# First layer of a decoder: the front of one group woven step by step with the rest of the group before

## What was changed

The front of a group (A and B) becomes `early`, and the rest of it (C, attention, D's gate, with the routing of the group before) becomes `behind`. On each engine `woven` lays them in one fixed order: 18 rounds, each with one step of either half group's front of group g+1, then two steps of the rest of group g. The attention goes from 8 units of 800 columns to 16 steps of 400, and turns (transposes) lie two steps behind the scores, values three. The front keeps PSUM banks 0 to 3, the rest banks 4 to 7. The front has buffers of its own (`xnX`, `hTX`, `qTX`, `pTX`), laid over the place of the third expert's weights, which are therefore loaded after the last front. The attention's output goes from PSUM to a tile `oT` by ScalarE. Front and rest have scratch of their own for the norms, and the loads of x, ctxT and ctxk for the next group are each issued as soon as their own buffer is free. TensorE's side:

```diff
+ROUNDS, STEPS = 18, 19
...
+def woven(x0, x1, y):
+    for _ in range(ROUNDS):
+        for st in (x0, x1, y, y):
+            next(st)
...
+        ahead_ = experts[:, 2 * W0:3 * W0]
+        xnX = ahead_[0:S, 0:NB * D].rearrange("p (b n) -> p b n", b=NB)
...
             with e.Fori(0, NG - 1) as g:
+                W(e, "A_xb", g, 1, 1)
+                e.dma_start(xin[:], x_d[g + 1]).then_inc(ld["x"].sem, 16)
+                W(e, "B_s", g, 1, 1)
+                e.dma_start(ctxT[:], ctxT_d[g + 1]).then_inc(ld["ctxT"].sem, 16)
                 W(e, "B_oTp", g, 1, 1)
-                load_group(g + 1)
+                e.dma_start(ctxk, ctx_d[g + 1]).then_inc(ld["ctxk"].sem, 16)
...
+            def attend(g):
+                def scores(m):
+                    b, c, q = step_of(m)
+                    W(e, "C_bd", g, m // 2 + 1)
+                    if m >= 2:
+                        W(e, "C_sub", g, m - 1)
+                    o = bank(4 + m % 2, S, 4 * S)
...
+                def turn(m):
+                    W(e, "C_e", g, m + 1)
+                    if m >= 1:
+                        W(e, "C_pT", g, m)
...
+                def values(m):
+                    b, c, q = step_of(m)
+                    W(e, "C_pT", g, m + 1)
+                    W(e, "C_vs", g, b + 1)
...
+                for n in range(STEPS):
+                    if n < 16:
+                        scores(n)
+                    if 2 <= n <= 17:
+                        turn(n - 2)
+                    if n >= 3:
+                        values(n - 3)
+                    yield
+
+            def behind(g, routed):
+                yield
+                if routed:
+                    ahead(g - 1)
+                yield
+                for h in range(2):
+                    turn_pe(e, "C_", g, h, "hTp", 4 + 2 * h, xn, ("C_xn", 1))
+                    yield
+                for h in range(2):
+                    W(e, "C_hT", g, 1, h)
+                    if h == 1 and routed:
+                        e.wait_ge(r_placed.sem, r_placed.at(g - 1))
+                    proj_pe(e, h, wv("C_v", DC), hT, 5 + 2 * h, "C_vp")
+                    projT_pe(e, h, wv("C_k", DC), hT, 4 + 2 * h, "C_kTp")
+                    yield
...
+                yield from attend(g)
...
-            in_turn(before_c(0, 0), before_c(0, 1))
-            from_c(0)
-            with e.Fori(1, NG) as g:
-                in_turn(before_c(g, 0), before_c(g, 1), ahead(g - 1))
-                from_c(g)
-            list(ahead(NG - 1))
+            in_turn(early(0, 0), early(0, 1))
+            woven(early(1, 0), early(1, 1), behind(0, False))
+            with e.Fori(1, NG - 1) as g:
+                woven(early(g + 1, 0), early(g + 1, 1), behind(g, True))
+            list(behind(NG - 1, True))
+            ahead(NG - 1)
```

More of the change, by code:

```diff
@@ L313, in decoder @@
         bq4 = smt(2, P)
[L314 removed]
+        assert sm_o[0] <= 1408
         ld = {n: sig("ld_" + n) for n in ("wt", "rows", "cst", "picks", "wq", "x", "ctxT", "ctxk", "ctxT3", "e1", "out", "fill")}
[L318 removed]
+        ld_e0 = [sig("ld_e0_first")] * 2 + [sig(f"ld_e0_{i}") for i in range(2, E0)]
         ld_xt = [sig(f"ld_xt_{i}") for i in range(NXT)]
@@ L345, in stage, with halves @@
                 names[prefix + n] = sig(prefix + n, per)
-        def halves(name, per, phase1, phase3=""):
-            sem = ctx.enter_context(nc.semaphore(name))
+        def halves(name, per, phase1, phase3="", sem_name=None):
+            sem = ctx.enter_context(nc.semaphore(sem_name or name))
             base = 0
@@ L369, in decoder @@
             halves(n, 1, stages1, stages3)
-        for n in ("in_p", "in", "ss", "rn", "q", "shn", "shTp", "shT", "angp", "ang", "trig", "comb", "phi",
-                  "phiTp", "phiT", "lg"):
+        for n, stages1 in (("mv", "CD"), ("rstd", "CD"), ("xn", "CD"), ("hTp", "CD"), ("hT", "CD"), ("out", "C"),
+                           ("xb", "C"), ("qTp", "C"), ("qT", "C")):
+            halves(n, 1, stages1, "", "late_" + n)
+        f_twins = {"in_p": ("s", 32), "in": ("nm", 32), "q": ("e", 32), "shTp": ("pTp", 32), "ang": ("pT", 32),
+                   "angp": ("av", 32), "trig": ("o", 4), "ss": ("rs", 1), "shT": ("kh", 8), "phiTp": ("kvp", 20),
+                   "phi": ("kv", 12), "comb": ("stp", 8), "phiT": ("sta", 4), "shn": ("std", 4)}
+        for n, (f, per) in f_twins.items():
+            sem = ctx.enter_context(nc.semaphore(f"A_{n}_F_{f}"))
+            names["A_" + n] = Signal(sem, 2, 0, 2)
+            names["F_" + f] = Signal(sem, per, 2 * NG)
+        for n in ("rn", "lg"):
             sem_name = "A" + n
@@ L378, in decoder @@
                 names[f"{stage_}_{n}"] = names.pop(f"{stage_}_AB{n}")
-        for n in ("kqTp", "kqT", "qbkp", "s"):
+        for n in ("kqTp", "kqT", "qbkp", "qbk", "s"):
             sem_name = "B" + n
@@ L388, in decoder @@
         names["E_v"] = Signal(names["E_p"].sem, 6, 4, 2)
[L389 to L392, removed]
+        for n, per1, per3 in (("bd", 8, 8), ("vs", 4, 4), ("s", 16, 8), ("sub", 16, 8), ("e", 16, 8), ("pTp", 16, 8),
+                              ("pT", 16, 8), ("av", 16, 8), ("rs", 2, 1)):
+            shared(n, per1, per3, "C", "E")
+        stage("C_", {"oT": 2})
+        stage("F_", {"pad": 1, "ql": 2, "kl": 8})
         stage("G_", {"h": 9, "act": 9, "hid": 9, "o": 9, "acc": 1, "top": 1, "gTp": 1, "gT": 1})
@@ L646, in self_pool, with step_of, quad @@
                     send(u)
+        def step_of(m):
+            b, r = divmod(m, 4)
+            return b, r // 2, r % 2
+        def quad(buf, m):
+            return buf[0:S, m % 4 // 2, m % 2 * 400:m % 2 * 400 + 400]
         def over_heads(e, dst, q, b, c):
@@ L753, in _ @@
             e.wait_ge(tern_go.sem, 1)
-            for i in range(3):
+            for i in range(2):
                 e.dma_start(every[:, i * W0:(i + 1) * W0], e0_d[i]).then_inc(ld_e0[i].sem, 16)
-            W(e, "B_oTp", NG - 1, 1, 1)
+            W(e, "B_s", NG - 1, 1, 1)
             e.dma_start(ctxT[:], ctxT_d[0]).then_inc(ld["ctxT3"].sem, 16)
-            W(e, "C_av", NG - 1, 2 * NB)
-            W(e, "C_rs", NG - 1)
+            W(e, "B_out", NG - 1, 1, 1)
+            e.dma_start(every[:, 2 * W0:3 * W0], e0_d[2]).then_inc(ld_e0[2].sem, 16)
+            W(e, "C_yT", NG - 1, 1, 1)
             for i in range(3, E0):
@@ L859, in _, with early @@
             e.wait_ge(prep_b.sem, 1)
-            def before_c(g, h):
-                b0, t, bs = 4 * h, tok(h), list(enumerate(seqs(h)))
-                yield from toT_pe(e, "A_", g, h, "hTp", b0, xn, ("A_xn", 1))
+            def early(g, h):
+                p, q, t, bs = 2 * h, 2 * h + 1, tok(h), list(enumerate(seqs(h)))
+                yield
+                turn_pe(e, "A_", g, h, "hTp", p, xnX, ("A_xn", 1))
                 yield
@@ new lines, in behind @@
+            def behind(g, routed):
+                yield
+                if routed:
+                    ahead(g - 1)
+                yield
+                for h in range(2):
+                    turn_pe(e, "C_", g, h, "hTp", 4 + 2 * h, xn, ("C_xn", 1))
+                    yield
+                for h in range(2):
[4 more added lines that the diff above has]
+                    projT_pe(e, h, wv("C_k", DC), hT, 4 + 2 * h, "C_kTp")
+                    yield
+                for h in range(2):
+                    W(e, "C_v", g, 1, h)
+                    projT_pe(e, h, wv("C_q", DC), hT, 5 + 2 * h, "C_qTp")
+                yield
+                yield from attend(g)
+                for h in range(2):
+                    turn_pe(e, "C_", g, h, "rTp", 4 + 2 * h, xn, ("C_rx", 1))
+                    yield
+                for h in range(2):
+                    W(e, "C_yT", g, 1, h)
+                    proj_pe(e, h, wv("C_o", DC), qT, 5 + 2 * h, "C_out")
+                    yield
+                yield
+                yield
+                for h in range(2):
+                    turn_pe(e, "D_", g, h, "hTp", 4 + 2 * h, xd, ("D_xn", 1))
+                    yield
+                for h in range(2):
+                    scores_pe(e, "D_", g, h, wv("D_gate", DC), 5 + 2 * h)
+                    yield
@@ L1305, in _, with early @@
             e.activation(tempc[:, 1:2], tempc[:, 1:2], ACT.Ln, bias=1.0).then_inc(exp_out.sem, 1)
-            def before_c(g, h):
-                b0, t, o = 4 * h, tok(h), own(h)
-                yield from toT_act(e, "A_", g, h, "hTp", "hT", b0, hT)
+            def early(g, h):
+                p, q, t, o = 2 * h, 2 * h + 1, tok(h), own(h)
+                yield
+                turn_act(e, "A_", g, h, "hTp", "hT", p, hTX)
                 yield
@@ L1366, in before_c, with attend @@
-                inc(e.activation(qT[:, :, t], part(b0 + 3), ACT.Copy, scale=HD ** -0.5), "C_qT")
-            def after_c(g, h):
-                yield from toT_act(e, "C_", g, h, "rTp", "rT", 4 * h, hT)
```

(250 more changed lines are left out.)

185 lines of the change are left out of this document (97 added, 88 removed).

## The program it belongs to

```python
# layer 0
x = x + attn0(layernorm(x))           # A: tanh charge, cos/sin features, 100x100 softmax with decay and mask
x = x + xattn0(layernorm(x), ctx)     # B: single-head cross-attention over 361 keys
h = layernorm(x)                      # C: layernorm(scale, shift), 16-head causal self-attention
x = x + ffn0(h)                       #    D: layernorm, gate, 8 experts, top 2, SiLU
# layer 1
x = x + bitlinear_attn1(layernorm(x)) # E
x = x + xattn1(layernorm(x), ctx)     # F
x = x + moe1(layernorm(x))            # G
```

## The kernel as it stood

| | us |
|---|---|
| time before, median of 3 runs (lowest to highest) | 1757.67 (1749.76 to 1759.74) |
| time of the profiled execution | 1750.97 |
| its span on the core | 1749.3 |
| busy: TensorE matmul / weight load | 1288.6 (74%) / 903.6 (52%) |
| busy: VectorE / ScalarE / GpSimd | 989.1 (57%) / 505.2 (29%) / 411.9 (24%) |

### One profiled run, no edit

The page is one execution under the profiler, slowest core; times in us unless marked ns, Lnnn a source line. Parts: engine busy times, 40 slices in busy tenths (PEclk is TensorE's granted clock), DMA queues, the critical chain, the costliest instruction groups (busy, mean ns, idle before and its releaser), DMA issues.

```text
span 1749.3 us, 24353 instructions
## 1 busy us (share of the span) xinstructions
PE 1288.6 (74%) x7936; PEld 903.6 (52%) x7936; DVE 989.1 (57%) x2088; ACT 505.2 (29%) x1201; POOL 411.9 (24%) x528
## 2 busy tenths in 40 slices
PE   2676677577666759998145988859888598885988
PEld 1554464355445436665123765437654476554865
DVE  4446526535453623332577777667676676766852
ACT  2222223122122312221012642226412263232630
POOL 1032125116212420000662111221113221132100
PEclk9687679578667969999567998969999699997998
DMA  9410010009200321110131421015210152102501
GB/s 375 171 44 1 1 44 20 1 24 394 101 0 19 141 101 49 43 48 28 45 111 44 104 67 38 11 43 110 61 39 11 43 118 52 39 10 61 122 14 47
DMA packets 69685, 122.28 MB, mean 70 GB/s; under 512 B 25404, under 2 KB 55100, under 8 KB 68032
## 3 DMA queue, kind: packets, MB, share of 16 engines
q1 hardware_dynamic: 63936, 110.04, 21.1%
q0 software_dynamic: 5632, 10.77, 2.2%
HBM read 67.69 MB, written 53.07 MB: 69 GB/s over the span
## 4 chain that ended last, share of the span: by engine, by line
issue 50%; PE 26%; POOL 11%; DVE 5%; POOLq 4%; ACT 2%; DMA 1%; DVEq 1%; SPq 0%; ACTq 0%
PE ps L1022 6%; PE ps L1041 3%; PE ps L1269 3%; POOL headbd L634 3%; PE ps L547 2%; POOL experts L1574 2%; PE ps L490 1%; PE ps L482 1%; PE ps L1195 1%; POOLq L1591 1%; POOL xn L533 1%; POOL small L439 1%; DVE probs L589 1%; POOL tok_d L1546 1%; POOL x L1520 1%
## 5 line engine op out<-in xcount | busy, mean ns | idle before, releaser
L1474 ACT ACTIVATE probs<-ps,small 100x361 f32<-100x361 f32 x256 | 141.5, 558 | 93.5 <-DVE small L2086 89.0
L464 PE MATMUL ps<-cst,xn 100*128 100x100 f32 x256 | 50.9, 352 | 120.3 <-DVE xn L428 82.1
L634 POOL TENSOR_TENSOR headbd<-kT,cst 128x800 f32<-128x800 f32 x64 | 97.5, 1527 | 164.5 <-DVE kT L1976 100.0
L2086 DVE TENSOR_REDUCE small<-ps 100x2 f32<-100x722 f32 x128 | 115.6, 906 | 35.6 <-PE ps L1181 35.6
L547 PE MATMUL ps<-headbd,qT 128*100 128x400 f32 x256 | 113.3, 524 | 21.5 <-POOL headbd L634 21.5
L1022 PE MATMUL ps<-every,xT_t 128*128 x256 | 122.3, 601 | 0.4 <-issue 0.4
L1269 PE MATMUL ps<-hT,experts 128*128 128x400 f32 x288 | 114.1, 546 | 1.2 <-DVE small L667 1.2
L1195 PE MATMUL ps<-cst,probs 100*121 100x100 f32 x768 | 104.0, 271 | 8.2 <-DVE probsT L2094 7.7
L464 PEld LDWEIGHTS ps<-cst,xn 100*128 100x128 f32 x256 | 35.8, 198 | 138.0 <-DVE xn L428 83.8
L1195 PEld LDWEIGHTS ps<-cst,probs 100*121 100x121 f32 x768 | 94.7, 185 | 22.7 <-issue 14.3
L611 ACT ACTIVATE probs<-probs 100x800 f32<-100x800 f32 x64 | 55.7, 870 | 170.6 <-DVE probs L589 170.6
(11 more groups left out here) (303 smaller groups left out, 2719.3 us busy)
## 6 DMA issues: line engine op xcount, KB each, us to landing
k_stack<-key_d SPq DMA_DIRECT2D x192, 90.5 KB, 3.2
tok_d<-wt SPq DMA_DIRECT2D x1, 14848.0 KB
res_d<-wt SPq DMA_DIRECT2D x1, 14848.0 KB
every<-e_d SPq DMA_DIRECT2D x8, 1536.0 KB, 18.4
ctxT<-ctxT_d SPq DMA_DIRECT2D x8, 726.0 KB, 5.3
key_d<-k_hi SPq DMA_DIRECT2D x32, 181.0 KB, 3.0
key_d<-k_lo SPq DMA_DIRECT2D x32, 181.0 KB, 3.4
gates<-gate_d SPq DMA_DIRECT2D x28, 200.0 KB, 4.4
```

Source lines behind the costliest of these rows:

```text
L464: ins = e.transpose(part(b0)[:, c, i * S:(i + 1) * S], src[:, b, c * P:(c + 1) * P], identS)
L634: inc(e.tensor_tensor(headbd[:, u % 2], keysT[:, c, b * S:(b + 1) * S].unsqueeze(1).broadcast_to([P, HC, S]), cs("head").unsqueeze(2).broa ...
L1474: ins = e.activation(f_e[:, n % 2, i, 0:LC], bank(2 * (n % 2) + i, S, LC), ACT.Exp, bias=h_nm[:, n % 2, i:i + 1], accum_out=h_sum[:, b, h: ...
L2086: inc(e.tensor_reduce(h_nm[:, n % 2, 0:2], ps[0:S, 2 * (n % 2):2 * (n % 2) + 2, 0:LC], AX, ALU.max, negate=True), "F_nm")
```

## A guess before measuring

The prediction took latency to bound the first layer: three periods falling from 152 to 118 us save 102 us, the last rear costs some 10 more, net 90 off 1757.7, giving 1668 us, range 1628 to 1718.

## Measured

Run time went down by 3.4%.

| | before | after |
|---|---|---|
| median, us (lowest to highest) | 1754.58 (1749.76 to 1759.74) | 1694.97 (1691.93 to 1698.36) |
| span of the profiled execution, us | 1749.3 | 1694.1 |
| C's norm of group 0 to that of group 3, us (three periods) | 449.27 | 378.04 |
| from there to the first expert matmul, us | 91.57 | 97.80 |
| from there to the end, us | 1112.0 | 1120.5 |

The ratio is 0.966, 95% interval 0.9623 to 0.9698: 59.6 us or 3.4% faster. The medians of before are those of the runs beside the changed kernel. A period is measured here between the first `TENSOR_SCALAR` of GpSimd in C's norm of two groups. It was 149.8 us on average and is 126.0 now.

What follows compares the result with a forecast made beforehand.

Steps and rivals of the forecast that it cites:

- latency: First layer's groups: no engine fills the 152.0 us period; two half-group chains alternate and every step waits for another engine.
- The rival that the time would not fall: Woven first-layer rounds: fixed queue order adds front and rear step latencies, period about 152 us, total 1772 us; slower 0.05.
- The size of a woven period: First layer, front over the previous group's rear: 118 us in place of 152, saving 3 x 34 = 102 us.
- the nearest floor: Woven period: TensorE's own 101 us is the nearer floor, above the longer chain's 77; perhaps 85 at a higher clock.
- The last rest: Last group's rear, alone after the weave: some 10 us more, from twice as many steps and halves no longer offset.
- The sum: Whole kernel: 102 us from three periods, some 10 us lost in the last rear, net 90 us off 1757.7.

## Afterwards

### Why the prediction was right, and where its sum was off

**What bounds the first layer.** The forecast said latency: no engine filled the 152 us of a group, and overlapping the front of one group with the rest of another would turn idle time into work. That was right, and it is the main cause of the gain: with the weave alone undone, and everything else of the change kept, the kernel took 1757.1 us, 1.0025 of before (1.0010 to 1.0041), against 1695.0 with it. Three periods take 378.0 us woven, 442.4 with the weave undone and 449.3 before. Of the 71.2 us between before and woven, 53.7 are idle time of TensorE, and 17.5 are matmuls that took 283.8 us in place of 301.3, at a granted clock of 0.81 in place of 0.75.

**The rival that the time would not fall.** It said that a fixed order makes each round cost a front step plus a rear step, so that the period stays at 152 us. The period fell to 126.0 on average. Part of the rival is true all the same: in the period followed, TensorE still waits 12.6 us for copies by ScalarE, and 10.3 of these go back to attention steps that stand behind front steps on VectorE. It also waits 6.6 us for the routing and 4.5 for a norm, which belong to the rest itself.

**The size of a woven period, the step that failed.** The forecast took TensorE's 101 us of busy time as the nearest floor and put the period at 118 us, 34 below 152, thus 102 us in three. Measured were 126.0 us against a mean of 149.8, thus 71.2 us in three. Of the 30.8 us that are missing, 24.0 are the woven periods, and 6.7 come from taking one period of 152.0 us for the mean of three. The runs put much of the longer period down to front and rest standing in each other's way on VectorE. Leaving out 9.8 us of VectorE's work in the front (angles and polynomial) took 14.9 us off a period, to 111.1, below the 118 of the forecast; leaving out some 11 us of TensorE's projections took 4.8. That neither engine alone bounds the period is shown by these two runs; that the two take turns on one chain fits them in kind, but had forecast about 10 us for each, and the rest of the difference is argued below. Nor is it parted how much of the 14.9 us is the front's own shorter chain, and how much the queue that the rest finds free. VectorE, at 78.6 us busy in 128.7, does not look like a bottleneck.

**Why VectorE's time was the dearer.** The steps left out held VectorE's queue for 11.3 us with the pauses between them, not for 9.8 alone. Beyond that the rows show the granted clock going along: with less VectorE work it was 0.87 in the three periods and the same 1616 matmuls took 264.4 us, as against 0.81 and 283.8; with less TensorE work it fell to 0.77 (each a mean over stretches at its two levels, 1.2 and 2.4 GHz), and nearly half of what had been taken away came back as slower matmuls (17.4 us less busy, where about 32 went). Read so, a pause forced by VectorE was paid twice here, and time given back by TensorE was partly eaten. That the clock follows from the pauses is read from these rows; no run sets it by itself.

**Order within the round.** Placing one rear step between the two halves' front steps gave 0.9643 of before (0.9620 to 0.9666), not told apart from the change's 0.966 (0.9623 to 0.9698). A period was 2.2 us shorter, with two more table loads of ScalarE in it, 1.28 us each, so up to 4.8 us may lie in the place of VectorE's work within a round; its amount weighed more: 14.9 us went with 9.8 us of it.

**The last rest.** The forecast gave it 10 us more, for twice as many steps and halves that no longer run offset. It took 97.8 us to the first expert matmul, 91.6 before: 6.2 us, and 5.1 with the weave undone. In the periods the finer steps cost nothing that shows, together with the own buffers and earlier loads: with the weave undone a period was 147.5 us, against 149.8 before.

**The sum.** The forecast took 102 us less 10 and rounded to 90. By the profiles 71.2 us came from the periods, 6.2 went to the last rest and 1.3 to the first front, so the experts start 63.7 us earlier. The medians differ by 59.6 us, the spans of the two profiles by 55.2. Between the 63.7 and the 55.2 lie the experts and the second layer, 8.5 us longer in the profile after. Most of it, 7.5 us, is in three periods of the second layer, 648.8 us in place of 641.3; the same work took 658.3 us in another execution of the kernel before, at granted clocks of 0.88, 0.91 and 0.87. So the 8.5 us lie within what executions of one kernel differ by; that none of them is due to the change is not shown.

### What to carry to other kernels

Where two dependent chains each leave every engine partly idle, laying one over the other in a fixed order can pay at once (here 16% of a period), but the busiest engine's busy time is not the floor to reckon with: here the period stayed at 126.0 us with that engine busy for 94.6, as steps of one chain stood in the queues behind steps of the other. Before putting a number on it, look in the front chain for runs of short dependent steps on one engine and count them as time in which the other chain may stand still (here one such run of 7.6 us on VectorE stopped TensorE for 5.65). To tell what bounds such a woven loop, take a like amount of work from each engine in turn; here a microsecond of the engine with the lower busy time was worth more than three of the other (14.9 us for 9.8, against 4.8 for 11).

### What the runs showed of the hardware that was not expected

A short VectorE step can last as long as a GpSimd instruction that runs beside it. GpSimd's head mask and two of VectorE's small steps, in the period after:

```profile
252.17 1.52 POOL L1708 TENSOR_TENSOR headbd<-kT,cst 128x800 f32<-128x800 f32 x1 [2.15 <-PE ps L1044]
...
262.38 1.52 POOL L1708 TENSOR_TENSOR headbd<-kT,cst 128x800 f32<-128x800 f32 x1 [7.23 <-PE ps L1044]
```

```profile
252.25 1.56 DVE L1917 TENSOR_SCALAR values_<-values_ 64x200 f32<-64x200 f32 x1
...
256.00 0.26 DVE L1917 TENSOR_SCALAR values_<-values_ 64x200 f32<-64x200 f32 x1
...
262.41 1.64 DVE L1936 SCALAR_TENSOR_TENSOR values_<-values_,small 100x128 f32<-100x128 f32 x1
...
264.48 0.29 DVE L1936 SCALAR_TENSOR_TENSOR values_<-values_,small 100x128 f32<-100x128 f32 x1
```

The first `L1917` starts 0.08 us behind the mask and ends 0.12 us after its end, 1.56 us for what takes 0.26 alone; the first `L1936` likewise, 1.64 for 0.29. Each lasts some 1.3 us longer than alone, so about 2.6 of the 9.8 us of VectorE's work whose removal took 14.9 us off a period were such waiting. By the Trainium skill, page "SBUF — State Buffer", section "Who interferes with whom", a VectorE instruction in a two-port mode, or with two inputs in SBUF against a GpSimd instruction that reads SBUF, waits for the whole of a GpSimd instruction that came first. The trace agrees, with these times; what it cost in all was not measured by itself.
